# The first phase's loops of a graph network written out on three engines

## The diff under test

TensorE, ScalarE and VectorE run the first phase through a new function, straight, in which every group is written out. SyncE keeps its loop in the first phase, and all loops of the second phase are kept. The bodies are the same.

```diff
-A_STEPS, B_STEPS = 100, 48
+B_STEPS = 48
...
+def straight(groups, body, step, lag=LAG):
+
+    for i in range(groups + lag):
+        body(i, i % step, i // 2, i // step)
...
-            over_groups(pe, GROUPS, body_a, step=4)
+            straight(GROUPS, body_a, 4)
             over_groups(pe, GROUPS, body_b, step=4, lag=B_LAG)
...
-            over_groups(act, GROUPS, body_a, step=4)
+            straight(GROUPS, body_a, 4)
             act.wait_ge(xd_in, 16 * CHUNKS)
...
-            over_groups(dve, GROUPS, body_a, ch, A_STEPS, step=4)
+            straight(GROUPS, body_a, 4)
             dve.wait_ge(a_run, GROUPS)
```

## The program it belongs to

```python
def _L0_gnn_ref(h, edge_index, adj_v, deg_v, W, b, ...):
    Wh = h @ W + b
    Wr, Wc = Wh[row], Wh[col]
    sim = sum(Wr * Wc) / maximum(norm(Wr) * norm(Wc), EPS)
    base = adj_v * softplus(...) * (row != col)
    prop_pos = segment_sum((base * relu(sim))[:, None] * Wc, row)
    prop_neg = segment_sum((base * -relu(-sim))[:, None] * Wc, row)
    return scale * (coeff[0] * prop_pos + coeff[1] * prop_neg + coeff[2] * Wh)

def _L1_gnn_ref(x, edge_index, edge_feat, We1, be1, We2, be2, Wn1, bn1, Wn2, bn2):
    m_input = concatenate([x[row], x[col], edge_feat], axis=-1)
    m_ij = silu(silu(m_input @ We1.T + be1) @ We2.T + be2)
    agg = segment_sum(m_ij, row)
    h2 = silu(concatenate([x, agg], axis=-1) @ Wn1.T + bn1)
    return h2 @ Wn2.T + bn2

x = _layernorm(x + _L0_gnn_ref(x, ...))
x = _layernorm(x + _L1_gnn_ref(x, ...))
```

## The kernel as it stood

| what | value |
| --- | --- |
| median of 3 timed runs | 1777.09 us (1733.41 to 1804.97) |
| the profiled execution, its time | 1749.64 us |
| the profiled execution, its span | 1747.9 us |
| instructions | 34395 |
| TensorE busy | 1179.9 us, 68% |
| VectorE busy | 1189.8 us, 68% |
| ScalarE busy | 699.6 us, 40% |
| GpSimd busy | 1170.7 us, 67% |
| chain that ended last | PE 35%, DVE 28%, issue 26%, ACT 6% |
| instruction queues | 111 packets, 0.91 MB and 18 packets, 0.29 MB |
| mean granted TensorE clock | 0.861 of full speed |

### Profiler output for the unedited kernel

One profiled execution on the slowest core, in us unless ns is written; L12 is line 12 of the kernel. 1 busy time (PEld: TensorE's weight loads), 2 busy tenths in 40 slices (PEclk: granted clock), 3 DMA queues, 4 the chain that ended last, 5 costly groups with the idle time before them and its releaser, 6 DMA issues.

```text
span 1747.9 us, 34395 instructions
## 1 busy us (share of the span) xinstructions
PE 1179.9 (68%) x6462; PEld 892.4 (51%) x6462; DVE 1189.8 (68%) x4072; ACT 699.6 (40%) x1475; POOL 1170.7 (67%) x1190
## 2 busy tenths in 40 slices
PE   0106766778777777777777777746777777777773
PEld 0004555656565666656565666634444544544442
DVE  7776777776767667676667666666666766676663
ACT  2003444444444444444444444323444444444441
POOL 7777774576676766766766766235777777777764
PEclk9999999988898989898898988867878888888786
DMA  8983443232333332333333222121111111111110
GB/s 194 348 316 106 138 149 111 74 89 72 79 83 86 83 84 76 80 83 83 81 86 78 82 79 75 53 67 33 35 32 34 38 33 33 35 38 33 33 25 14
DMA packets 130375, 146.39 MB, mean 84 GB/s; under 512 B 77396, under 2 KB 80097, under 8 KB 130118
## 3 DMA queue, kind: packets, MB, share of 16 engines
q1 hardware_dynamic: 78128, 77.98, 14.9%
q0 software_dynamic: 37632, 41.31, 11.2%
q10 hardware_dynamic: 14486, 25.90, 3.9%
HBM read 65.11 MB, written 80.48 MB: 83 GB/s over the span
## 4 chain that ended last, share of the span: by engine, by line
PE 35%; DVE 28%; issue 26%; ACT 6%; DVEq 3%; ACTq 0%; DMA 0%; POOL 0%; SPq 0%; POOLq 0%
PE p_e L540 4%; PE p_z L702 4%; PE p_t L574 4%; DVE y_all L952 4%; DVE ry L1117 3%; PE p_o L696 3%; DVE rw L1113 3%; DVE rw L1115 3%; PE p_w L619 2%; PE p_z L540 2%; PE p_x L566 2%; ACT sqd L761 2%; PE p_s L623 2%; DVE run L1250 2%; ACT x1d L899 2%
## 5 line engine op out<-in xcount | busy, mean ns | idle before, releaser
L456 POOL DMA_INDIRECT prop_sums<-sm,sum_at x196 | 195.8, 999 | 194.1 <-DVE sm L1263 141.0
L460 POOL DMA_INDIRECT out_dram<-sm,out_at x196 | 207.2, 1057 | 100.3 <-issue 58.7
L452 POOL DMA_INDIRECT xg<-edge_rows,edge_at x196 | 188.2, 960 | 80.1 <-issue 77.0
L452 POOL DMA_INDIRECT xg<-prop_sums,dst_at x196 | 192.7, 983 | 68.9 <-issue 58.9
L452 POOL DMA_INDIRECT xg<-in_x_dram,src_at x196 | 190.0, 970 | 64.7 <-issue 59.7
L452 POOL DMA_INDIRECT y_all<-in_x_dram,dst_i x196 | 190.5, 972 | 59.6 <-issue 59.6
L1148 DVE TENSOR_REDUCE raw<-sqd 128x8 f32<-128x512 f32 x98 | 67.0, 684 | 143.4 <-ACT sqd L761 142.4
L574 PE MATMUL p_t<-x1t,wt 128*128 128x512 f32 x196 | 128.9, 745 | 45.4 <-ACT x1t L768 43.9
L540 PEld LDWEIGHTS p_o<-n_w,hd 128*128 128x128 f32 x784 | 125.9, 228 | 6.1
L540 PE MATMUL p_o<-n_w,hd 128*128 128x128 f32 x784 | 125.4, 313 | 0.0
L761 ACT ACTIVATE sqd<-p_e 128x512 f32<-128x512 f32 x87 | 52.0, 597 | 176.7 <-PE p_e L540 175.8
(11 more groups left out here) (244 smaller groups left out, 3173.2 us busy)
## 6 DMA issues: line engine op xcount, KB each, us to landing
prop_sums<-y_all SPq DMA_DIRECT2D x49, 512.0 KB, 5.9
xd<-in_x_dram SPq DMA_DIRECT2D x98, 256.0 KB
out_dram<-od ACTq DMA_DIRECT2D x98, 256.0 KB
edge_rows<-y_all SPq DMA_DIRECT2D x14, 686.0 KB, 4.1
prop_sorted<-sm SPq DMA_DIRECT2D x49, 128.0 KB, 2.0
xd<-prop_sorted SPq DMA_DIRECT2D x25, 128.0 KB
y_all<-in_x_dram,dst_i POOLq DMA_INDIRECT x196, 2.6
xg<-in_x_dram,src_at POOLq DMA_INDIRECT x196
```

The lines of the kernel that those rows point to most:

```text
L452: nc.gpsimd.indirect_dma_start(to, None, table, bass.IndirectOffsetOnAxis(ap=index, axis=0))\
L456: nc.gpsimd.indirect_dma_start(table, bass.IndirectOffsetOnAxis(ap=index, axis=0), of, None)\
L460: nc.gpsimd.indirect_dma_start(table, bass.IndirectOffsetOnAxis(ap=index, axis=0), of, None, bounds_check=N - 1, oob_is_err=False).then_in ...
```

## Expected

The prediction took the first phase to be bound by the TensorE, ScalarE and VectorE ring. Jumps (8 us) plus loop body (27 us) made 35 us off 1777, so 1742 us, with a range of 1700 to 1785 us.

## Measured

The edit cost 1.6% of the run time.

| | before | written out |
| --- | --- | --- |
| median of 20 timed runs | 1772.61 us (1733.41 to 1804.97) | 1780.88 us (1758.71 to 1797.71) |
| profiled execution, time (span) | 1749.64 us (1747.9) | 1769.66 us (1767.7) |
| mean granted TensorE clock of that execution | 0.861 | 0.830 |

The ratio of the times is 1.0161, 95% interval 1.0112 to 1.0209. The runs of the kernel before scatter over 71 us, and every ratio in this document is taken against the faster part of them only, so the ratio is larger than that of the medians (1780.88 / 1772.61 = 1.005). Over all 20 runs of each kernel the means differ by 6.8 us (95% interval -2.3 to 15.9), so it isn't shown that the written-out kernel is slower on average. The expected gain isn't there.

The account below looks back on a forecast made before the run.

Parts of the forecast that it names:

- The expected gain: First phase written out on three engines: 35 us off 1777 us; chance of faster by over 2% was 0.45.
- the sum behind it: First phase: 8 us from the jumps plus 27 us from the loop body, 35 us off 1777.
- a ring: First phase: TensorE, ScalarE and VectorE hand work round, no engine always busy; the phase advances at that pace.
- Ten jumps: VectorE, first-phase loop: each 2.91 us stall costs the ring about 0.76 us, some 8 us over the phase.
- The shorter wait in the group behind the jump: VectorE's wait for sqd, 0.45 us against 2.60 us without a jump: most of the stall isn't lost.
- The written-out body: Three groups without a jump: 52.41 us in the loop, 49.56 us written out; 2.85 us a pass, 27 us counted.
- nine tenths of the 31 us: Body saving over eleven passes, reduced to 27 us because the written-out groups ran while the pipeline fills.
- The strongest way to a slower kernel: Longer code late mid-group, TensorE above all: 43 us added, near 1820 us; slower by over 2%: chance 0.07.

## Looking back

### Why the prediction was wrong

The main cause of the outcome: VectorE's loop stood still for 2.9 us at each jump back. With that stall gone, TensorE's idle stretches fell so that its clock was at the lower level for longer (granted 0.82 in place of 0.89 between 380 and 1000 us), and that cost at least what the stall had. With TensorE's idle stretches filled by matmuls that nobody needs, the clock stood at 1.00 and 0.99 and the written-out kernel was 40.5 us faster than the kernel with loops (1651.51 against 1692.01 us). Without fillers it gained nothing: the medians are 1780.88 and 1772.61 us.

The first phase can be measured on VectorE's scan, which each group of edges has once. From the first scan to the last it took 827.1 us before (322.1 to 1149.2) and 855.1 us written out (319.7 to 1174.8), so 28.0 us more. Filled, it took 771.5 us with loops (323.0 to 1094.5) and 731.4 us written out (325.1 to 1056.5), so 40.1 us less. In these profiled executions the clock took 40.1 + 28.0, some 68 us. The one of the unfilled kernel before took 1749.64 us, less than its median of 1772.61 us; by the medians of all runs it is 40.5 + 8.3, some 49 us. Both figures are estimates, and they take the fillers to cost both kernels the same.

The median of 1780.88 us still fell inside the stated 1700 to 1785 us. That is luck: the range was widened for the scatter of the runs, while the sum behind it forecast 35 us of gain that didn't come.

Point by point:

- The phase goes at the pace of a ring in which TensorE makes p_e, ScalarE squares it to sqd, and VectorE reduces that and gives x1d back. Right. When the jump's stall went, VectorE's wait for ScalarE's sqd, which waits for TensorE, grew from 81.1 to 133.5 us between 380 and 1000 us.
- Ten jumps were to cost 0.76 us each, some 8 us, because VectorE's wait for sqd behind a jump was 0.45 us in place of 2.60. The cost of a jump was undersized. The shorter wait in the group behind the jump was taken for time given back; at an equal clock four groups took 64.45 us with the loops and 60.49 us without, and 2.78 us of the difference lie at the jump. So nearly all of the 2.9 us reaches the ring.
- The written-out body was to save 2.85 us a pass, 27 us in all (nine tenths of the 31 us are 28, a small slip). Oversized: with the clock held up it is 1.18 us in the three groups without a jump. The written-out groups that it was read from ran ahead of the loop and at a granted clock of 0.93, the loop's groups at 0.90, so a part of the 2.85 us belonged to the clock. The two errors cancel by luck: 35 us were forecast, and 40.5 us came at an equal clock.
- The step that failed is the one that isn't in the sum: that a time taken off the ring comes off the kernel while TensorE's matmuls keep their duration. They didn't: in the same 620 us a matmul keeps TensorE for 171 ns in place of 158. The ring has a term that depends on where TensorE's idle stretches lie. The trace of the kernel before already showed that TensorE's matmuls had two durations; these are two equal pairs in the same loop:

```profile
496.37 2.05 PE L574 MATMUL p_t<-x1t,wt 128*128 128x512 f32 x2 [0.19 <-ACT x1t L768]
505.47 1.10 PE L574 MATMUL p_t<-x1t,wt 128*128 128x512 f32 x2 [0.61 <-ACT x1t L768]
```

- The strongest way to a slower kernel was to be code that arrives too late in the middle of groups. It gave the right direction by a cause that isn't there. VectorE waits for nothing unexplained any more (27.2 us of such waits before), and with TensorE's loop alone put back the kernel took 1787.53 us, no less than the written-out kernel's 1780.88.

That a stall of that size at those places raises the clock, without anything else of VectorE's loop, is shown by the written-out kernel with 3.0 us of useless reductions at the ten places of the jumps: 1741.01 us, clock 0.87. With VectorE's real loop put back alone it was 1770.04 us and 0.87, so the loop has the stall's help and also costs of its own. How far the two parts go there wasn't separated. Why the clock falls at one moment and not at another stays open: the traces show only that idle stretches of equal length were followed by different lengths of low clock.

On TensorE's clock the traces showed a fall during or just behind idle stretches of 2.1 to 3.8 us and a return while TensorE was busy. The Trainium skill, "TensorE: Matmul & The Clock Gate", Part 1, puts it so: "the default state is throttled, and activity releases the throttle." With that rule the traces agree: 0.82 and 0.89 with the idle stretches, 1.00 and 0.99 with matmuls in them. The same section puts the ramp, as it comes at the start of a kernel's matmuls, at less than 1% of a typical kernel's span. Here the clock fell again at nearly every idle stretch, and the fillers took the written-out kernel from 1780.88 to 1651.51 us, 7.3%.

### What to carry to other kernels

Before you count a stall's removal as gain, look at TensorE's granted clock in that stretch: where its mean stands between its two levels (0.89 here) the time can depend on where TensorE idles, and a saving on another engine can lower it. Test such a change with TensorE's idle stretches filled by matmuls, in both kernels: here this turned a change without gain (1772.61 to 1780.88 us) into a gain of 40.5 us, and the fillers took 129 us off the written-out kernel. In a ring, a shorter wait behind a stall doesn't show that the stall was absorbed. Where a kernel's runs scatter (71 us here), one profile may show a clock that its usual run doesn't have, so compare the clocks of all runs.

### What the hardware showed that wasn't expected

- A jump back on VectorE, over a body of four groups, stands still for 2.7 to 3.1 us in the traces of this case. The Trainium skill, "Advanced Engine Details and Errata", Control Flow Timing, has about 51 ns for a branch and about 108 ns for one with a comparison; a measured stall of 2.9 us at the loop's end is some 27 times the latter. What fills it wasn't tried.
- Idle stretches of 3.1 us on TensorE are followed by 5.3 to 5.6 us at half the clock in nearly every case in the written-out kernel. With 3.0 us of useless work on VectorE added at ten places they are followed by none, by 3.4 us or by some 5.5 us.
- An idle stretch of only 2.2 us was enough for 3.4 us at half the clock in one case and for 10 us in another of the same kernel.
- One kernel's time follows its clock: among 19 runs of the kernel before beside the experiments, the fastest took 1737.99 us at a mean clock of 0.865 and the slowest 1803.45 us at 0.826. The filled kernels, four runs each, lay between 1647.42 and 1655.59 us and between 1689.76 and 1697.00 us.
